# Another order of TensorE's work around gate, expansion and projection in a four-layer image kernel

**Profiler page.** How to read it: one execution, slowest core, us unless ns; L and a number is a source line. 1 busy time by engine, 2 the same in 40 slices (tenths; PEclk the granted TensorE clock), 3 DMA queues, 4 the chain that set the end, 5 groups by cost and what they waited for, 6 DMA issues and landing times. The chain is left out here.

```text
span 6697.9 us, 130352 instructions
## 1 busy us (share of the span) xinstructions
PE 6343.4 (95%) x47744; PEld 4370.9 (65%) x47744; DVE 4377.2 (65%) x14119; ACT 3619.7 (54%) x8525; POOL 2393.7 (36%) x2576
## 2 busy tenths in 40 slices
PE   4899999998999999999999989999999899999986
PEld 3666766666666666666666666667666566666664
DVE  1566666666666666667666666666666666666664
ACT  2455555555555555455555555555555555555553
POOL 3333333333333333333433433433333333333320
PEclk9999999999999999999999999999999999999996
DMA  4233333232332332332332333332332323323310
GB/s 99 51 74 67 63 76 71 58 76 58 68 78 59 68 77 60 65 78 57 71 77 58 70 66 62 77 70 59 76 72 57 75 59 68 78 60 69 77 43 6
DMA packets 775623, 443.87 MB, mean 66 GB/s; under 512 B 383985, under 2 KB 762115, under 8 KB 774946
## 3 DMA queue, kind: packets, MB, share of 16 engines
q1 hardware_dynamic: 774946, 435.15, 30.9%
HBM read 23.76 MB, written 19.27 MB: 6 GB/s over the span
## 5 line engine op out<-in xcount | busy, mean ns | idle before, releaser
L1485 POOL TENSOR_TENSOR wmat<-c_diag,kerg 128x320 f32<-128x320 f32 x2304 | 2044.1, 928 | 2689.0 <-issue 1230.2
L491 PE MATMUL PA<-hR,wmat 128*64 128x196 f32 x23040 | 2207.0, 336 | 119.7 <-PEq L1516 59.2
L491 PEld LDWEIGHTS PA<-hR,wmat 128*64 128x64 f32 x23040 | 1541.0, 136 | 742.6 <-issue 469.9
L553 PE MATMUL PB<-accC,wps 128*96 128x448 f32 (+3 forms) x1280 | 507.4, 540 | 2.0 <-DVE wps L1162 2.0
L520 PE MATMUL PA<-xcur,c_exp_w 96*128 96x392 f32 x1024 | 490.0, 608 | 2.9 <-ACT h1p L880 1.3
L870 ACT ACTIVATE accR<-PA 128x392 f32<-128x392 f32 x576 | 286.2, 497 | 349.3 <-PE PA L491 339.1
L880 ACT ACTIVATE h1p<-PA,bn 128x392 f32<-128x392 f32 x512 | 339.2, 678 | 219.6 <-PE PA L520 209.7
L553 PEld LDWEIGHTS PB<-accC,wps 128*96 128x96 f32 (+1 forms) x1280 | 212.1, 179 | 319.1 <-issue 238.5
L936 ACT ACTIVATE room<-PD 128x784 f16<-128x784 f32 x320 | 262.8, 821 | 256.5 <-PE PD L458 256.3
L1504 POOL TENSOR_TENSOR v<-enh,x 96x784 f32<-96x784 f32 x64 | 119.9, 1874 | 786.3 <-DVE enh L1379 786.3
L1341 DVE TENSOR_TENSOR big<-PC,c_mask 112x308 f32<-112x308 f32 (+2 forms) x448 | 200.4, 447 | 304.0 <-PE PC L698 304.0
(11 more groups left out here) (229 smaller groups left out, 11326.7 us busy)
## 6 DMA issues: line engine op xcount, KB each, us to landing
hR<-h1p SPq DMA_DIRECT2D x1024, 106.0 KB, 2.3
hR<-h1p SPq DMA_DIRECT2D x512, 212.0 KB, 4.9
accC<-accR SPq DMA_DIRECT2D x512, 196.0 KB, 3.5
hR<-h1x SPq DMA_DIRECT2D x512, 53.0 KB, 4.4
kerg<-kernp SPq DMA_DIRECT2D x512, 50.0 KB, 2.4
xcur<-in_x SPq DMA_DIRECT2D x64, 294.0 KB, 5.0
out_dram<-xw SPq DMA_DIRECT2D x64, 294.0 KB, 6.3
accC<-accR SPq DMA_DIRECT2D x128, 98.0 KB, 2.7
```

What stands on the lines that cost most here:

```text
L491: ins = pe.matmul(PA[64 * t:64 * t + 64, bank("C", q), p % 2 * CW:(p % 2 + 1) * CW], wmat[:, p % WSLOTS, t, dx].rearrange("p c r -> p (c r ...
L553: m = pe.matmul(PB[0:C, r, 0:ACOL[r]], wps[0:kept, n, :], data, start=(n == 0), stop=(n == NB - 1))
L1485: m = gp.tensor_tensor(wmat[:, p % WSLOTS, t], cst["diag"][:].unsqueeze(1).unsqueeze(3).to_broadcast([128, K5, GC, ROUT]), taps.unsqueeze( ...
```

**Timings so far.**

- median of 3 runs: 6705.51 us (6702.85 to 6712.52)
- the profiled execution: 6699.69 us, span 6697.9 us
- TensorE matmul: 6343.4 us busy, 95%
- VectorE: 4377.2 us, 65%
- ScalarE: 3619.7 us, 54%
- GpSimd: 2393.7 us, 36%
- granted TensorE clock, mean of the span: 0.963

**Reference program.**

```python
# layer 0, per image
rw   = softmax(relu(mean(x) @ r_w1.T + r_b1) @ r_w2.T + r_b2)      # 4 experts
out  = silu(bn1(exp_w @ x))                                        # "expand", 96 -> 576 channels
out  = silu(bn2(dwconv5x5(out, sum_e rw[e] * dw_w[e])))            # "conv"
z    = silu(mean(out) @ se_w1.T + se_b1)                           # "excite"
sc   = sigmoid(z @ se_w2.T + se_b2)                                # "gate", 576 logits
x    = x + bn3((sum_e rw[e] * pw_w[e]) @ (out * sc))               # "project", 576 -> 96
# layer 1: x + local top-8 attention and feed-forward of groupnorm(x)
# layer 2: t + fourier mixer(ln(t)), then t + quantised feed-forward (ln(t))
# layer 3: t + linear attention(ln(t)), then t + quantised feed-forward (ln(t))
```

**Change tried.** It changes the order of instructions on TensorE and, in one place, on ScalarE; no product, tile or semaphore is added or removed. `excite(0)` becomes `excite()`, and `excite(1)`, gate's five products, becomes `gate(ns)`, called in four parts around expansions 5, 6 and 7. `rest(0)`, the transposes for layer 2's feed-forward, goes from behind ten conv steps to behind five. Conv steps 10 to 14 stand in front of `project`, and the counts between the later steps are moved with them. ScalarE's `gate(1)`, the tanh, stands behind all four evictions `keep("E", ...)` instead of behind two.

```diff
-                        def excite(k):
-                            if b and k == 0:
+                        def excite():
+                            if b:
                                 pe.wait_ge(ready["dw_out"], at["dw_out"] + 1)
...
                                 m.then_inc(ready["se_h"], 1)
-                            elif b:
+
+                        def gate(ns):
+
+                            if b:
                                 pe.wait_ge(ready["se_z"], at["se_z"] + 1)
-                                for n in range(NB):
+                                for n in ns:
                                     m = pe.matmul(PB[0:128, 1, n:n + 1], cst["se_w2"][:, n * 128:(n + 1) * 128], z[:], start=True, stop=True)
-                                m.then_inc(ready["se_logit"], 1)
+                                if n == NB - 1:
+                                    m.then_inc(ready["se_logit"], 1)
...
+                        conv(5)
+                        rest(0)
                         conv(10)
-                        rest(0)
-                        excite(0)
+                        excite()
                         expand((4,))
-                        excite(1)
-                        expand((5, 6, 7))
+                        gate((0,))
+                        expand((5,))
+                        gate((1,))
+                        expand((6,))
+                        gate((2, 3))
+                        expand((7,))
+                        gate((4,))
+                        conv(15)
                         project(range(0, 2))
-                        conv(16)
+                        conv(20)
                         if b:
 
                             pe.wait_ge(ready["gn_moments"], at["gn_moments"] + 1)
...
-                        conv(24)
+                        conv(26)
                         if b:
 
                             pe.wait_ge(ready["gn_out"], at["gn_out"] + 1)
...
-                        conv(35)
+                        conv(37)
...
-                        conv(37)
+                        conv(39)
...
-                                    conv(39)
+                                    conv(41)
...
-                                    conv(40 + t * 3 // 2 - 2)
+                                    conv(40 + t * 4 // 3)
...
-                        keep("E", (4, 5))
+                        keep("E", (4, 5, 6, 7))
                         gate(1)
-                        keep("E", (6, 7))
```

**Effect.** The edit saved 0.71% of the run time.

| | before | after |
|---|---|---|
| median | 6704.48 us (6702.85 to 6712.52) | 6656.07 us (6653.37 to 6667.48) |
| ratio | | 0.9929, 95% interval 0.9914 to 0.9945 |
| span of the profiled execution | 6697.9 us | 6665.7 us |
| mean granted clock of it | 0.963 | 0.976 |

The kernel became faster by 0.7%, 48 us. The profiled execution of after is the slowest of its four (6667.48 us), so it shows 32 us of the 48.

A forecast was written before the change was run, and what follows sets the result against it. TensorE, busy for 95% of the span, was taken as the bound. At most 1.66 us an image, less 0.2 to 0.3 and 0.1, was put at net 1.2 us, times 60 images 72 us: 6630 us, range 6575 to 6695.

The forecast's parts named there:

- The clock falls behind gate: Squeeze-and-excite to projection: granted clock falls to 0.58 and 0.56 for most of some 4 us, behind ten one-column matmuls.
- The old order loses 1.66 us an image: Last three expansions and projection: 11.47 us against 9.81 us, slow clock and weight wait together, at most 100 us a run.
- the pair: Two successive images, last three expansions and projection: 9.81 us without delay, 11.47 us in the next; source of the 1.66 us.
- The wait for the scaled weights is covered: Before projection: five conv steps, about 1.8 us, almost cover tanh and the 1.19 us scaling, leaving 0.2 to 0.3 us.
- The shorter covers of the group norm: Group norm's moments and output get five and six conv steps instead of six and eight; may give back 0.1 us.
- adds no arithmetic: Whole reordered stretch: gate's products go between expansions and transposes move forward, with no arithmetic added and no cost counted.
- should mostly hold: Expansions with gate between them: columns streamed just before are denser, so the clock mostly stays up; no size given.
- The strongest way to the other side: Clock falls later, inside conv steps and projection; shorter group norm covers add 0.3 us an image: 6725 us; slower 0.08.

**Why the direction was right and the size too large.**

The forecast was 6630 us with a range of 6575 to 6695; 6656 us was measured, a gain of 48 us where 75 were forecast.

**The main cause** of the 48 us is TensorE's granted clock. It was low, at 1.2 instead of 2.4 GHz, in 52 of 54 images behind gate's ten one-column matmuls (five products of two matmuls each), and it is low in 11 of 54 with the new order. An image in which it stays up takes the same in both kernels, 98.85 us before and 98.82 us after, while the mean image went from 99.98 to 99.39 us: low clock cost 1.13 us an image before and costs 0.57 us now. The five conv steps in front of projection made the kernel before 21 us faster when they were added alone (6704.5 to 6683.4 us, low images 52 to 35); gate spread between the expansions on top of them, with the tanh behind all four evictions, took off another 32 us (to 6651.3 us, 10 low images); the moved transposes gave nothing on top of both (6656.1 us with all three). That the thin products bring the fall was shown by their number: with the conv steps in front of projection and gate together, one product, five columns wide, gave 6555.1 us and the clock fell in no image, five gave 6683.4 us and a low clock in 35 images, ten gave 6851.2 us and a low clock in all 54, while the five products by themselves take only 1.20 us an image, 77 us of a run. Whether it is the few columns, the many weight loads or the length of the stretch that counts, no run separates.

The Trainium skill, "TensorE: Matmul & The Clock Gate", Part 1, says that half the clock is the default state and that activity releases it, and warns of idle gaps. These traces agree on the two levels, but the fall needs no idle gap: in the kernel before, the matmuls had no idle time in the 5 us ahead of 45 of the 50 falls.

Point by point:

- *The clock falls behind gate, and the order of the products is why.* Right, as above. The fall began 2.3 to 4.6 us behind the start of the excite products, that is up to some 2 us behind gate's last matmul and not always right behind it.
- *The old order loses 1.66 us an image, about 0.6 of it by waiting for the scaled weights.* The sum holds on average, the split does not. In the slow image of the pair the weights were ready at 1675.22 and the expansions, at half clock, ended at 1675.45: no matmul waited, and all of the 1.66 us was half clock. The 36.3 us of waiting were nearly all idle time of the weight loads while matmuls still ran; the matmuls themselves stood idle for 2.0 us in the whole run. Here is an image of before without a fall, in which they did wait:

```profile
756.25 2.62 PE L520 MATMUL PA<-xcur,c_exp_w 96*128 96x392 f32 x6
759.27 7.33 PE L553 MATMUL PB<-accC,wps 128*96 128x448 f32 x20 [0.40 <-DVE wps L1162]
```

Without a wait and without a fall the old order with five conv steps in front of projection takes 98.40 us an image; the kernel before took 99.98 us, 1.58 us more: 0.45 us up to its own image without a fall, and 1.13 us for the falls on top. That one pair came so near this mean is partly luck: its slow image had 3.4 us of half clock, and more than a quarter of the images had 6.8.
- *The wait for the scaled weights is covered but for 0.2 to 0.3 us.* Too careful: the weights were ready 0.55 us early, and the matmuls stood idle for them only once in the whole run, for 1.2 us. The 1.19 us of VectorE's scaling had been read from the old order, in an image where GpSimd built conv matrices during 0.67 us of it; where GpSimd did not, in the old order too, the scaling took 0.66 us, and behind the new place of gate it always did.
- *The shorter covers of the group norm may cost 0.1 us.* They cost nothing that shows. From the first conv step behind projection to the group matmul it was 2.14 us before with six conv steps and 1.82 us with five; from there to the next transposes 3.07 us with eight and 2.40 us with six, which is the conv steps' own time.
- *The change "adds no arithmetic", so cutting gate and the conv stream into more pieces is put at nothing.* **This step failed.** Undisturbed, the new order is itself slower by 0.42 us an image (98.82 against 98.40 us with the conv steps alone), about 27 us of the run. With gate together again the undisturbed image took 98.57 us instead of 98.82, so spreading costs 0.25 us: ten thin matmuls in a row take 1.20 us, the four parts between the expansions 1.45 us. A likely reason, which no run isolates, is that the weight loads at the edges of each part have no long stream to hide behind. With the transposes put back it took 98.68 us, so their place costs 0.14 us: the conv stream is cut once more. The Trainium skill, "TensorE: Matmul & The Clock Gate", section "LDWEIGHTS (loading the stationary operand)", has a load's time go with its columns, by which 128 columns would be about 107 ns, an estimate. In the trace the loads of the ten thin matmuls start 111 ns apart, which agrees, though each is shown as 181 to 187 ns long.
- *The clock "should mostly hold".* Right in kind, but the rest was counted as nothing. In 11 of 54 images it was still low, and most falls now cost 3.23 us (102.05 against 98.82, with 6.8 us of half clock), where before a fall cost 0.7 us (3.4 us of half clock) or 2.3 us (6.8 us), counted from an image that has the wait. That is 0.57 us an image in the profiled execution, the slowest of four; the 11 us by which the median run is faster leave about 0.4.

The sum as it is: 1.58 saved, 0.42 given back to the order itself, 0.4 to 0.57 to the falls that are left; 0.59 to 0.76 us an image, 38 to 49 us for 64 images; 32 us (profiled executions) and 48 us (medians) were measured. The forecast's own terms, 1.66 less 0.2 to 0.3 less 0.1, come to 1.26 to 1.36 us, and it went on with 1.2; that rounding brought it nearer.

- *The strongest way to the other side* was that the clock falls all the same, only later. It does in the images that still fall, and it happens throughout where the conv steps are missing in front of projection: gate spread without them cost 6822.6 us, since the logits now come behind the last expansion, TensorE stands idle for 1.25 us, and the clock falls behind that. So gate spread and the transposes moved, without the conv steps, made the kernel 118 us slower than before.

What is open: why the clock falls in some images of the same order and not in others. The order of instructions and their times up to the fall are the same in both, and yet the fall begins anywhere from 2.3 to 4.6 us behind the start of excite in the kernel before. So the instructions of the image alone do not set its instant; what does was not worked out here.

**What to carry to other kernels.**

A TensorE that is busy for 100% of a stretch can still run at half its clock: look at the granted clock beside the busy share, stretch by stretch, and at what the matmuls ahead of a fall stream. Keep one-column products apart with wide ones between them and work ahead of any wait that follows, but price the split itself, here 0.25 us an image for gate in four parts. And when a row says that an instruction waited, see whether the matmuls or only their weight loads stood idle. Before pricing a change from one pair of images, count the event in all of them, before and after, with the undisturbed image as the floor: that floor says at once what an order costs by itself.

**What the runs showed of the hardware that was not expected.**

- How often the clock was low went with the number of one-column matmuls in a row, with no idle time ahead of the fall: 1 product (five columns wide), no fall in 54 images; 5 products, low in 35 images; 10 products, in 54. Weight loads and length of the stretch grew with them.
- An idle 1.25 us behind such products brings the fall too: the clock was low in 46 of 54 images in the kernel without the conv steps ahead of projection, against 11 with them, and 27 of its 44 falls began in the idle time or behind it.
- Falls have different prices. With the five conv steps added to the kernel before, 3.4 us of half clock cost 1.3 us where only the three expansions were hit (98.40 to 99.72); in the kernel after 6.8 us cost 3.2 us, with conv steps and projection in it. In the kernel before 3.4 us often cost 0.7 us, counted from an image in which the matmuls waited 0.40 us for projection's weights anyway.
- Cutting ten conv steps (40 matmuls) into two pieces costs 0.14 us an image (98.68 to 98.82).
- VectorE's scaling of the projection weights took 0.66 us by itself and 1.19 us where GpSimd built conv matrices during 0.67 us of it.
